# A fused attention and expert block: the output projection moved one double step back

## The diff under test

The output projection of a double step goes from three places later on TensorE to directly behind the values, and it is that of k-3 in place of k-2. The first matmul into p_acc for a sequence is now the shared expert's output, which waits for `y_ready`; the output projection no longer waits for it. The values wait for the copy of the values before them. `finish` stands one double step later, and earlier within VectorE's double step. The loops are one double step longer. In the first sequences the turns of the normalised groups and of the expert weights stand at other double steps; GpSimd adds a sequence before the tiles of its double step, and the last tiles one double step earlier.

```diff
+def duo_added_at(k, end):
+    u = Duo(k - 3 if k >= DS * (END_R - 1) + 4 else k - 4, end)
+    return u if u.routed else None
...
-        group_turns = (0, 1, 2, 3, 5, 6, 7, 9, 10, 11, 14, 15, 17, 18, 19)
-        w13_turns = (4, 8, 12, 16, 20, 22, 23, 24)
-        w2_turns = (26, 27)
-        max_at, softmax_at, first_at, second_at = (9, 21), (10, 22), (11, 23), (12, 24)
-        count_at, place_at, place_first_at, place_second_at = (13, 25), (13, 25), (14, 26), (15, 27)
+        group_turns = (0, 1, 2, 4, 5, 6, 8, 9, 10, 14, 16, 17, 18, 20, 21)
+        w13_turns = (3, 6, 7, 15, 19, 22, 23, 27)
+        w2_turns = (11, 24)
+        max_at, softmax_at, first_at, second_at = (9, 22), (10, 23), (11, 24), (12, 25)
+        count_at, place_at, place_first_at, place_second_at = (13, 26), (13, 26), (14, 27), (15, 28)
...
# GpSimd, double step k
+                if seq_added_at(k, B) is not None:
+                    add_seq(seq_added_at(k, B))
                 for i in range(2):
...
-                    if duo(k - 4).routed:
-                        add_tile(duo(k - 4), i)
+                    if duo_added_at(k, B):
+                        add_tile(duo_added_at(k, B), i)
                 scatter_slots(1, k, 1, scatters_at(1, k))
-                if seq_added_at(k, B) is not None:
-                    add_seq(seq_added_at(k, B))
...
# TensorE, values(k)
                 pe.wait_ge(v_scaled, k + 1)
-
+                if k:
+                    pe.wait_ge(heads_ready, k)
...
# TensorE, out_projection(k)
-                if d == 0 and b:
-                    pe.wait_ge(y_ready, b)
...
-                                        start=(d == 0 and x == 0 and tt == 0), stop=False, skip_group_check=True)
+                                        start=False, stop=False, skip_group_check=True)
...
# TensorE, unit_out(u, k)
                 if u.shared:
+                    if u.b:
+                        pe.wait_ge(y_ready, u.b)
                     for i in range(2):
-                        ins = pe.matmul(p_acc[...], aT[...], w2T[:, E * P:], start=False, stop=False,
+                        ins = pe.matmul(p_acc[...], aT[...], w2T[:, E * P:], start=(i == 0), stop=False,
...
# TensorE, double step k
                 scores(k)
                 values(k - 2)
+                out_projection(k - 3)
...
-                out_projection(k - 2)
                 if duo(k - 1).there or duo(k + 1).routed:
                     pe.wait_ge(heads_ready, k - 1)
...
-            for k in range(LAST + 2):
+            for k in range(LAST + 3):
...
# VectorE, double step k
                 mask_and_max(k, 0)
-                if group_at(k - 1) is not None:
-                    split_xnT(group_at(k - 1))
                 if u.there:
                     unit_product(u, 0)
                 mask_and_max(k, 1)
+                if group_at(k - 1) is not None:
+                    split_xnT(group_at(k - 1))
...
                     unit_clip(u)
                     unit_clip_linear(u)
+                if k > DS and k % DS == 2:
+                    finish(k // DS - 1)
...
-                if k > DS and k % DS == 1:
-                    finish(k // DS - 1)
                 if u.there:
                     unit_gate(u)
...
-            for k in range(LAST + 2):
+            for k in range(LAST + 3):
```

More of the change, by code:

```diff
@@ L57, in order_of_adds @@
     for k in range(DS * end + 3):
[L58 to L61, removed]
         b = seq_added_at(k, end)
@@ L65, in order_of_adds @@
             n += 1
+        u = duo_added_at(k, end)
+        if u is not None:
+            for i in range(2):
+                of_tile[u.r, i] = n
+                n += 1
     return of_tile, of_seq, n
@@ L974, in unit_out @@
                 if u.shared:
+                    if u.b:
+                        pe.wait_ge(y_ready, u.b)
                     for i in range(2):
-                        ins = pe.matmul(p_acc[:, i * P:(i + 1) * P], aT[:, u.n % 2, i, :], w2T[:, E * P:], start=False, stop=False,
+                        ins = pe.matmul(p_acc[:, i * P:(i + 1) * P], aT[:, u.n % 2, i, :], w2T[:, E * P:], start=(i == 0), stop=False,
                                         skip_group_check=True)
```

## The program it belongs to

```
x  : 32 sequences of 256 tokens, 128 wide
xn = layernorm(x)
q, k, v = xn Wq + bq, ...            16 heads of 64
scores  = q k^T / 8 + causal mask;   attn = softmax(scores, axis = queries)
att     = concat(attn v) Wc + bc
routed  = sum over the 2 best of 8 experts: weight * (swiglu((xn w1)(xn w3)) w2 + b2)
shared  = swiglu((xn sw1)(xn sw3)) sw2 + sb2
out     = x + att + routed + shared
```

## Baseline

| | |
|---|---|
| median of 3 runs | 1149.86 us |
| profiled execution, its own time | 1150.56 us |
| its span | 1148.6 us |
| TensorE matmuls busy (PE) | 1081.3 us, 94% |
| ScalarE busy (ACT) | 865.9 us, 75% |
| VectorE busy (DVE) | 775.8 us, 68% |
| granted clock of TensorE, mean | 0.981 |
| last add to DRAM lands at | 1138.73 us of the span |

### Its profile

One profiled execution on the slowest core, in us unless ns is written; L12 is line 12 of the kernel. 1 busy time (PEld: TensorE's weight loads), 2 busy tenths in 40 slices (PEclk: granted clock), 3 DMA queues, 4 the chain that ended last, 5 costly groups with the idle time before them and its releaser, 6 DMA issues.

```text
span 1148.6 us, 29511 instructions
## 1 busy us (share of the span) xinstructions
PE 1081.3 (94%) x9072; PEld 941.0 (82%) x9072; DVE 775.8 (68%) x3498; ACT 865.9 (75%) x3118; POOL 588.6 (51%) x560
## 2 busy tenths in 40 slices
PE   3898979999999999999999999999999999999994
PEld 1787768877888888888888888888888888888883
DVE  5674766578767767677676676676776767767662
ACT  2577656776787887888878878888788787887883
POOL 1212216876446776667775555454544455554422
PEclk9799989999999999999999999999999999999997
DMA  9475313411012222222222222422212222222213
GB/s 243 149 233 160 103 43 98 125 25 28 15 28 40 36 37 37 28 38 40 37 36 39 43 31 39 109 42 38 38 26 38 39 41 36 41 34 29 37 17 92
DMA packets 91630, 68.53 MB, mean 60 GB/s; under 512 B 17811, under 2 KB 85037, under 8 KB 91350
## 3 DMA queue, kind: packets, MB, share of 16 engines
q0 software_dynamic: 37936, 23.24, 16.6%
q1 hardware_dynamic: 45222, 39.21, 11.6%
q10 hardware_dynamic: 8320, 4.19, 1.4%
HBM read 39.97 MB, written 34.88 MB: 65 GB/s over the span
## 4 chain that ended last, share of the span: by engine, by line
PE 78%; DVE 7%; ACT 7%; issue 3%; DMA 3%; SPq 1%; DVEq 0%; POOL 0%; ACTq 0%; POOLq 0%
PE p_o L913 13%; PE p_acc L927 8%; PE p_sa L858 8%; PE p_h L758 6%; ACT probs L664 5%; PE p_v L758 4%; PE p_v L760 4%; PE p_v L759 4%; PE p_h L760 4%; PE p_h L759 4%; PE p_sk L863 4%; PE p_qk L984 3%; PE p_sb L858 2%; PE p_qk L758 2%; PE p_qk L759 2%
## 5 line engine op out<-in xcount | busy, mean ns | idle before, releaser
L664 ACT ACTIVATE probs<-masked_s,neg_max 128x256 f32<-128x256 f32 (+1 forms) x1024 | 450.9, 447 | 4.1 <-DVE neg_max L1219 3.9
L566 POOL DMA_INDIRECT sum_dram<-yu,slots x144 | 229.7, 1595 | 244.0 <-DMA sum_dram<-yu,slots 118.6
L1248 DVE TENSOR_TENSOR hgl<-p_h,h 128x256 f32<-128x256 f32 x208 | 87.9, 423 | 206.3 <-ACT h L684 203.6
L553 POOL DMA_INDIRECT xu<-xn_dram,slots x144 | 146.8, 1019 | 116.9 <-PE p_o L969 75.8
L684 ACT ACTIVATE h<-p_h 128x256 f32<-128x256 f32 x208 | 77.9, 374 | 168.7 <-PE p_h L760 168.7
L664 ACT ACTIVATION_READ_ACCUMULATOR probs<-masked_s,neg_max 128x1 f32 x1024 | 198.3, 194 | 0.0
L913 PE MATMUL p_o<-probs,vs 128*64 128x256 f32 (+1 forms) x2048 | 194.7, 332 | 2.6 <-ACT aT L696 1.9
L913 PEld LDWEIGHTS p_o<-probs,vs 128*64 128x64 f32 x2048 | 127.2, 136 | 56.1 <-issue 3.4
L863 PE MATMUL p_sk<-qk 64*128 64x128 f32 x1024 | 170.5, 287 | 0.0
L542 POOL DMA_INDIRECT slots_dram<-pairs,slot_row x128 | 126.2, 986 | 60.7 <-issue 37.5
L858 PE MATMUL p_sa<-qk 64*128 64x256 f32 x512 | 146.8, 407 | 2.3 <-DVE neg_max L1219 2.3
(11 more groups left out here) (193 smaller groups left out, 2694.9 us busy)
## 6 DMA issues: line engine op xcount, KB each, us to landing
xnT_dram<-xnT SPq DMA_DIRECT2D x32, 256.0 KB
xT<-xnT_dram SPq DMA_DIRECT2D x30, 256.0 KB, 2.8
xg<-in_L_attn_source SPq DMA_DIRECT2D x16, 256.0 KB, 3.2
xs<-in_L_attn_source ACTq DMA_DIRECT2D x8, 512.0 KB, 6.3
xn_dram<-xg SPq DMA_DIRECT2D x16, 256.0 KB, 3.7
sum_dram<-yout POOLq DMA_DIRECT2D x31, 128.0 KB
xu<-xn_dram,slots POOLq DMA_INDIRECT x144
sum_dram<-yu,slots POOLq DMA_INDIRECT x144
```

The costliest lines, as they stand in the source:

```text
L553: pool.indirect_dma_start(out=xu[:, u.r % 2, i, :], out_offset=None, in_=xn_dram[:, :], in_offset=bass.IndirectOffsetOnAxis(ap=slots[:, t, ...
L566: pool.indirect_dma_start(out=sum_dram[:, :], out_offset=bass.IndirectOffsetOnAxis(ap=slots[:, 2 * u.r + i, 0:1].bitcast(U32), axis=0), in ...
L664: ins = act.activation(probs[:, k % 2, x, hh, cols], masked_s[:, x, hh, cols], ACT.Exp, bias=neg_max[:, x, hh, kt:kt + 1], scale=-1.0, acc ...
```

## On the chip

Run time went up by 15.1%.

The changed kernel took 1322.24 us in the median of 4 runs, against 1149.44 us before: a ratio of 1.1506, 95% interval 1.149 to 1.1523. Forecast were 1232 us, in a range of 1190 to 1262. The direction was right; the loss was twice the forecast one.

What follows compares the result with a forecast made beforehand. The prediction took TensorE itself as the bound in the routed stretch, sequences 7 to 30. Its sum was 1150 + 70 + 19 - 6 = 1233 us; it predicted 1232 us, range 1190 to 1262.

Steps and rivals of the forecast that it cites:

- The wait itself: At the third double step, sequences 7 to 30: TensorE waits about 2.9 us for VectorE's read of p_acc, 70 us in all.
- only new waits count: In the routed stretch TensorE is busy 314.38 of 315 us, so moving the same eight matmuls gains nothing; only waits add time.
- The smaller wait: Values wait for the gathered tokens' split: 0.7 us slack overdrawn by about 0.4 us, two double steps a sequence, 19 us.
- the third: The wait for the gathered tokens' split in a sequence's remaining routed double step, claimed to be swallowed and add nothing.
- the larger wait: TensorE's wait at the third double step for the read of p_acc: about 2.9 us in 24 sequences, 70 us.
- The start and the end: First seven sequences: shorter or longer by some us; last adds, one double step earlier, may give back about 6 us.

## Looking back

### Why the prediction had the direction and half the size

**The main cause.** Every routed sequence gained one wait of about 3 us on TensorE, for VectorE to read the former sequence out of p_acc, the bank that the shared expert's output now opens. The wait cost twice: once as standing still (72.6 us in 24 waits) and once more as a slow clock behind it (the same matmuls busy for 76.7 us longer). Together they are 149.3 of the 172.8 us. With VectorE's read of p_acc moved a few instructions earlier, and nothing else, the kernel took 1185.15 us in place of 1322.24.

**The wait itself: forecast, and so it came.** The prediction said that VectorE's read of p_acc would end behind the clips of the double step, about 2.9 us after TensorE came to the shared output, in 24 sequences, 70 us. Measured were 2.99 us in the one that was followed instruction by instruction, and 72.6 us in all. Its parts held too: with the eight matmuls of 1.05 us moved ahead of the first expert product, ScalarE's run and the clips on VectorE came later by about that length (the linear clip ended 10.6 us after the first scores of its double step, against 9.7 before).

**The step that failed: "only new waits count".** The sum priced the standstill by its length and kept every matmul at its old duration. But after 3.0 us without work the granted clock was 0.53 for the next 6.8 us, near TensorE's lower level of 1.2 GHz, and scores and values ran there: sixteen matmuls of the values took 2.52 us in place of 1.52. Over the stretch the mean clock fell from 1.00 to 0.92. That the standing still does it, and not the new order, was shown from both sides: with the wait removed the clock was 1.00; with the read left late, but the time filled with 24 matmuls in each sequence whose result nothing reads, it was 1.00 as well, and the kernel took 1264.95 us, 57.3 us less than without the added work. This term was missing from the sum altogether. The Trainium skill, "TensorE: Matmul & The Clock Gate", section "HAM oscillation — how this bites in real kernels", tells of a kernel that waits some 3 to 5 us for a DMA ahead of each tile, so that each tile starts at the slow clock. This trace agrees, with waits for another engine of 2.99 us, 3.2 at most: all 96 matmuls of the shared output in the routed stretch, the first behind each of the 24 waits, took at least 421 ns, against 275 ns before.

**The smaller wait: size right by luck, cause wrong.** The prediction had the values wait for the split of the gathered tokens, 0.4 us in two double steps of each sequence, 19 us. (Its own terms, 1.05 us of delay less 0.71 us of slack, give 0.34 us and 16 us.) The trace showed 19.6 us, but ahead of the scores, in 70 gaps and with no releaser, so the two numbers agree by luck. The gaps were the two register loads of the expert numbers: in the kernel with the read earlier they took 30.5 us, and with the loads moved one double step sooner as well they vanished and the time fell from 1185.15 to 1175.97 us. Only then did the forecast wait appear, 20.5 us in 70 waits of 0.29 us, so in all three routed double steps of a sequence and not in two. The prediction had the third swallowed by the double step itself or by the larger wait; in that run the larger wait was gone, so it can't tell whether the larger one would have covered it. That the loads stand open because TensorE's sequencer lost its lead over the engine is argued from the order of the waits; no run measured the lead itself.

**The start and the end.** The start of the routed stretch was called open by some us; it came 5.0 us later. The end was to give back 6 us, since the last adds to DRAM are sent one double step sooner; it gave back 1.3. In the chain that ended last each add waits for the one before it, and takes 3.2 to 3.5 us with 0.5 to 0.7 us ahead of it. That run of adds begins sooner now, 13.5 us after the last product of gathered tokens in place of 18.3, but seven adds stand in it in place of six, and one add is worth most of the difference.

**The sum of what was found.** 72.6 + 76.7 + 19.6 + 5.0 - 1.3 = 172.6 us, against 172.8 measured. Undone in two steps, with the read earlier and then also the projection put back behind the second expert product, the time was 1149.90 us, about the one before; two differences cancel there, a routed stretch 10.9 us longer and a start of it 12.9 us sooner.

### What to carry to other kernels

A wait on TensorE is priced by its length and by the clock behind it: here each 3.0 us of standing still drew another 3.2 us (76.7 / 24) of slower matmuls after it. When the first write into a shared bank moves from one instruction to another, look at where the reader of the bank stands in its own engine's order in the very same step; moving that read ahead of slower, unrelated work took two moved lines and gave back 137.1 us. Where a wait can't be removed, work placed into it can keep the clock: here even matmuls whose result nothing reads gave back 57.3 us. Useful work in their place was not tried.

### What was not expected of the hardware

- Standing still for about 3 us once in a sequence lost the higher clock each time. With the read earlier, 30.5 us of short gaps in 70 places left it at 1.00.
- Two register loads on TensorE's queue, which cost nothing visible before the change, stood open as gaps of up to 0.4 us in the routed stretch of the changed kernel, and of up to 0.8 us with the read earlier, where no wait of the engine stands ahead of them. With the projection also put back, 11.5 us of the 30.5 us were left.
- With the read earlier and the projection back behind the second expert product, the routed stretch started 12.9 us sooner than before (283.2 against 296.1), and its greater length took 10.9 us of that back. No run tells whether the new turns of the first sequences or another part of the new order brought the sooner start.
